# Seventh stage: reciprocal row sums go through memory by SyncE's transfers in place of matmuls

## The chip, the cores and the metric

The kernel runs on one core of a Trainium2 chip, as one program of eight stages that follow one another with a barrier between them. The time is that of the whole program on the device, in microseconds (us). The change lies in the seventh stage alone.

## What is computed

`x` has 4 batches of 512 tokens with 256 values. Each stage adds a layer's output to it. The seventh is `x = x + _L3_xattn_ref(_layernorm(x), ctx_1024, mask, ...)`:

```python
scale = DIM_HEAD ** (-0.5)          # DIM_HEAD = 64, HEADS = 16
xn = layer_norm(x, ln_g, ln_b)
cn = layer_norm(context, cln_g, cln_b)
q = (xn @ Wq).reshape(b, n, HEADS, DIM_HEAD).transpose(0, 2, 1, 3) * scale
k, v = jnp.split(cn @ Wkv, 2, axis=-1)
sim = jnp.einsum('bhid,bjd->bhij', q, k) + mask[:, None, :, :]
attn = jax.nn.softmax(sim, axis=-1)
out = jnp.einsum('bhij,bjd->bhid', attn, v)
out = out.transpose(0, 2, 1, 3).reshape(b, n, INNER) @ Wout
val, gate = jnp.split(xn @ W1, 2, axis=-1)
out = out + jax.nn.silu(gate) * val @ W2
```

The softmax is divided late: the exponentials are weighed with `v` first, and each query's result is then multiplied by the reciprocal of its row sum.

## The kernel before

`parallel_attention_stage` handles the four batches in turn. For each: `head` (turning the normalised tokens and context, keys, values), `projections` (queries and the gated layer), the attention loop, then the output matmuls (`w2`, then `wout`).

Attention is cut into 64 units (`UNITS`) of one head and 128 queries; four units form a group, two heads by two blocks of queries. Every engine walks over step numbers `u` in an order written out by hand; the `LAG_` numbers say how many steps behind its scores a unit is worked on. Below, a step is named by `u % 4`.

- TensorE: at even steps the scores of two units (L3337, L3340, into PSUM banks 0 to 2; they wait until the bias of two units earlier is done, `biased_ready`, in `scores`); every step the transposes of unit u - 3 (L3350); at step 0 the weigh of the group that began 8 steps earlier (L3366) and behind it `spread_inv` (L3379).
- VectorE: each step the bias, mask addition with row maximum (L3562, an operation of its own, shown as CUSTOM_DVE_ANT_0); at step 0 behind it the copy of one unit's transposes (L3573); the reciprocals of four units' row sums at step 2 (`invert`, L3537); the scaling at step 3 (`scale`, L3544). During batches 0 to 2, at step 3 and ahead of the bias, pieces of the next batch's three layer norms.
- ScalarE: each step the exponential with the row sum (L3466, `total`), three of four transposes' copies (L3475), and `keep` (L3454).
- GpSimd: splits scaled results into two 16-bit parts (`parts`), and prepares the eighth stage's weights (L3090 to L3108), with transfers of its own.
- SyncE: issues the context's load and the mask's load (1 MB) of the next batch (L3202, L3205).

Row sums and reciprocals lie one query to a partition (`inv`, 128 x 4 a group); the weighed results lie one head value to a partition, queries along the row. So the reciprocals must become rows, repeated over 64 partitions per head. `spread_inv` does it with four matmuls, a reciprocal column repeated 64 times against the identity, into the second half of the weigh's bank; `keep` copies that to `inv_cols`, two buffers deep.

At a batch's end TensorE's order is: last weigh, last spread, 24 matmuls of `w2`, then both halves of the next batch's turned tokens (L155, `xn`). Their bank is claimed with a wait on the scalings:

```python
if n % RING < 2 and b:
    pe.wait_ge(scaled, b * GROUPS - 1 + n % RING)
```

## Time and profile before

| | us |
|---|---|
| median of 3 runs | 1930.45 |
| lowest and highest run | 1927.8, 1932.68 |
| the profiled execution, span | 1931.2 |
| TensorE busy in the span (matmuls) | 1597.2 (83%) |
| VectorE busy | 1039.7 (54%) |
| ScalarE busy | 853.4 (44%) |
| GpSimd busy | 526.6 (27%) |

PE is TensorE (PEld its weight loads), DVE VectorE, ACT ScalarE, POOL GpSimd, SP SyncE. A matmul record counts fp32 matmuls twice, and neighbouring ones overlap, so their starts say more than their durations. "Idle before <- X" is what the engine waited for; "issue" stands where the profile shows no releaser.

### The profile page before, as it was taken

The numbers are of one execution on the slowest core, as the hardware profiler recorded it, in microseconds if no ns is written. First come the engines' busy times: TensorE is split into PE (matmuls) and PEld (weight loads), VectorE is DVE, ScalarE is ACT, GpSimd is POOL, SyncE is SP. The second block draws the span as 40 slices with busy tenths as digits, with TensorE's granted clock in tenths as the row PEclk, the third lists the DMA queues.
The fourth block names the chain that finished last, engine by engine and source line by source line (L and its number), as shares of the span: only waits on it lengthen the run. The fifth ranks groups of instructions, "written<-read, shape, count | busy, mean of one in ns | idle before, by whom it ended". The sixth has DMA issues, their size and how long they took to land. (4 is left out here: it accounts for less than half of the span.)

```text
span 1931.2 us, 30471 instructions
## 1 busy us (share of the span) xinstructions
PE 1597.2 (83%) x10571; PEld 1046.1 (54%) x10574; DVE 1039.7 (54%) x2723; ACT 853.4 (44%) x1773; POOL 526.6 (27%) x566
## 2 busy tenths in 40 slices
PE   5999537783569958994899999999999963999994
PEld 2233237561246525773466655746756643888883
DVE  6543465557764164336685477378456546444443
ACT  2767303133512110232577377367557711555551
POOL 2000100001241016342337008206504505233321
PEclk8999866895889979997899999999999986999997
DMA  3000200201070112786114004203302213677775
GB/s 125 1 1 1 69 11 1 87 1 45 1 256 21 39 46 96 212 239 226 50 52 145 25 1 140 80 1 105 127 1 70 83 48 106 237 237 231 236 229 168
DMA packets 90976, 185.89 MB, mean 96 GB/s; under 512 B 10560, under 2 KB 56512, under 8 KB 90504
## 3 DMA queue, kind: packets, MB, share of 16 engines
q1 hardware_dynamic: 73320, 125.85, 20.1%
q0 software_dynamic: 17536, 58.51, 8.9%
q8 instruction: 67, 1.10, 0.2%
q14 instruction: 53, 0.43, 0.1%
HBM read 146.01 MB, written 44.40 MB: 99 GB/s over the span
## 5 line engine op out<-in xcount | busy, mean ns | idle before, releaser
L3466 ACT ACTIVATE l3x_prob<-l3x_biased,l3x_neg_max 128x512 f32<-128x512 f32 x256 | 183.8, 721 | 38.8 <-DVE l3x_neg_max L3562 35.4
L3562 DVE CUSTOM_DVE_ANT_0 l3x_biased<-ps,l3x_mask 128x512 f32<-128x512 f32 x256 | 173.6, 682 | 14.5 <-PE ps L3340 8.5
L2921 PE MATMUL ps<-l3f_x_hi,l3f_w 128*128 128x256 f16 x1012 | 171.3, 274 | 3.8 <-DVE l3f_x_lo L3048 2.4
L402 ACT ACTIVATE l0x_prob<-ps 128x1024 f32<-128x1024 f32 x128 | 122.6, 1027 | 79.5 <-PE ps L347 79.5
L3350 PE MATMUL ps<-ident,l3x_prob 128*128 128x128 f32 x1024 | 143.4, 284 | 1.4 <-ACT l3x_prob L3466 1.4
L2921 PE MATMUL ps<-l3f_x_lo,l3f_w 128*128 128x256 f16 x506 | 138.6, 274 | 0.0
L3475 ACT ACTIVATE l3x_probT<-ps 128x512 f32<-128x512 f32 x192 | 112.3, 587 | 44.1 <-PE ps L3350 43.8
L3366 PE MATMUL ps<-l3x_probT,l3x_v 128*64 128x256 f32 x1024 | 124.6, 385 | 5.0 <-ACT l3x_probT L3475 5.0
L3350 PEld LDWEIGHTS ps<-ident,l3x_prob 128*128 128x128 f32 x1024 | 112.6, 143 | 28.2 <-issue 22.4
L3037 DVE TENSOR_TENSOR l3f_h<-l3f_silu,ps 128x256 f32<-128x256 f32 x115 | 48.3, 421 | 140.6 <-ACT l3f_silu L2986 140.6
L2921 PEld LDWEIGHTS ps<-l3f_x_hi,l3f_w 128*128 128x128 f16 x1012 | 99.5, 98 | 18.6 <-issue 4.3
L2935 PE MATMUL ps<-l3f_w,l3f_h_hi 128*128 128x256 f16 x552 | 96.2, 274 | 0.0
L2879 POOL DMA_INDIRECT y_rows<-l3f_y,l3f_y_no x46 | 45.4, 988 | 181.3 <-ACT l3f_y L2995 174.3
L3366 PEld LDWEIGHTS ps<-l3x_probT,l3x_v 128*64 128x64 f32 x1024 | 67.8, 136 | 47.3 <-issue 12.0
L3573 DVE COPY l3x_probT<-ps 128x512 f32<-128x512 f32 x64 | 44.2, 691 | 89.6 <-PE ps L3350 88.8
L3337 PE MATMUL ps<-l3x_k_hi,l3x_q 128*128 128x512 f16 x256 | 78.2, 388 | 13.0 <-DVE l3x_neg_max L3562 12.8
L2986 ACT ACTIVATE l3f_silu<-ps 128x256 f32<-128x256 f32 x138 | 52.7, 382 | 81.8 <-PE ps L2921 80.2
L3263 PE MATMUL ps<-l3x_x_hi,l3x_w 128*128 128x512 f16 x256 | 81.9, 381 | 0.0
L3106 POOL TENSOR_TENSOR l3x_raw_parts<-l3x_raw,l3x_raw_parts 128x1088 f16<-128x1088 f32 x32 | 72.2, 2256 | 2.7
L367 PE MATMUL ps<-l0x_prob,l0x_v 128*32 128x512 f32 x512 | 68.0, 604 | 3.0 <-DVE l0x_oT L456 2.5
L3440 ACT ACTIVATE l3x_q<-ps 64x512 f16<-64x512 f32 x64 | 37.8, 591 | 60.4 <-PE ps L3263 60.0
L3234 POOL CAST l3x_o_hi<-l3x_o 128x256 f16<-128x256 f32 x64 | 28.1, 438 | 131.7 <-DVE l3x_o L3544 131.7
(619 smaller groups left out, 3609.1 us busy)
## 6 DMA issues: line engine op xcount, KB each, us to landing
l3f_w<-l3f_parts SPq DMA_DIRECT2D x23, 1408.0 KB, 6.7
l3f_w<-l3f_parts SPq DMA_DIRECT2D x23, 768.0 KB, 6.6
l3x_raw<-in_l3f_weights POOLq DMA_DIRECT2D x32, 544.0 KB, 4.0
l3f_parts<-l3x_raw_parts POOLq DMA_DIRECT2D x32, 544.0 KB, 3.2
l2f_w<-in_l2f_w SPq DMA_DIRECT2D x46, 256.0 KB, 3.2
xs_rows<-in_blank_rows SPq DMA_DIRECT2D x1, 5934.0 KB, 25.3
l2f_xs<-xs_rows SPq DMA_DIRECT2D x23, 258.0 KB, 3.4
l2f_y_in<-y_rows SPq DMA_DIRECT2D x8, 512.0 KB, 7.0
```

The source lines that it names most:

```text
L367: last = nc.tensor.matmul(ps[r:r + 32, AV_BANK, :], values[:, b % 2, j, 4 * g + head, :, :], probs[:, head, :], start=(j == 0 and at == 0) ...
L402: nc.scalar.activation(prob[:, n % KEPT, 2 * h:2 * h + 2, :], ps[:, bank:bank + 2, :], ACT.Sigmoid, scale=0.25).then_inc(prob_ready, 1)
L2921: last = nc.tensor.matmul(ps[:, f % RING, g * N:(g + 1) * N], w13[:, i, part, c * 2 * F + at:c * 2 * F + at + P], x[:, i, c, :], start=(n ...
L2935: last = nc.tensor.matmul(ps[:, 4 + i, j * D:(j + 1) * D], hT[0:m, i, f, j * P:(j + 1) * P], w2[0:m, i, part, f * D:(f + 1) * D], start=(n ...
L3106: G.tensor_tensor(lo, raw, hi, ALU.subtract).then_inc(self.lo_made, 1)
L3263: last = nc.tensor.matmul(out, a, b, start=(begin and n == 0), stop=(end and n == len(passes) - 1))
L3337: nc.tensor.matmul(ps[:, (u + i) % 3, :], q2[:, 2 * hp + i, tile], k_hi[:], start=True, stop=False)
L3350: last = nc.tensor.transpose(ps[:, turned_bank(unit), s * P:(s + 1) * P], prob[:, unit % 4, s * P:(s + 1) * P], core.ident[:])
L3366: last = nc.tensor.matmul(ps[rows, av_bank(group), 0:HALF].rearrange("p (j q) -> p j q", j=2), v[:, s, :], probT[:, group % 2, :, i, s * P ...
L3466: nc.scalar.activation(prob[:, unit % 4, :], biased[:, unit % 4, :], ACT.Exp, scale=-1.0, bias=neg_max[:, u // 4, u % 4:u % 4 + 1], accum_ ...
L3475: nc.scalar.activation(prob_slot(made), ps[:, turned_bank(made), :], ACT.Copy).then_inc(copied[0], 1)
L3562: V.tensor_tensor_reduce(out=biased[:, unit % 4, :], in0=ps[:, u % 3, :], in1=mask[:, u % 8 // 2, :], scale=-1.0, scalar=3.0e38, op0=ALU.a ...
```

## The change

The reciprocals are written with their four units as rows (`inv_rows` in memory, 4 x 128 values a group), one word at a time, and read back as 2 rows of 256 values, each repeated over 64 partitions, into `inv_cols`, now four buffers deep with one semaphore each. SyncE issues both transfers of a group and waits for the write before the read. `spread_inv` and `keep` are gone. `invert` moves from step 2 to step 1 and the scaling from step 3 to step 1, two steps later than before (`LAG_R` 13 for 11). SyncE's order per batch becomes: next context, groups 0 to 14, next mask, group 15.

```diff
--- before.py
+++ after.py
@@ -3132,7 +3132,8 @@
     GROUPS = UNITS // 4
     HALF = S // 2
 
-    LAG_T, LAG_ACT, LAG_DVE, LAG_O, LAG_S, LAG_R = 3, 2, 3, 8, 9, 11
+    LAG_T, LAG_ACT, LAG_DVE, LAG_O, LAG_R = 3, 2, 3, 8, 13
+    KEPT = 4
     HEAD = 2 * DC + 2
     RING = HEAD + HP
 
@@ -3170,7 +3171,7 @@
         o = st.sb("o", [P, 8, HALF])
         neg_max, total = st.sb("neg_max", [P, GROUPS, 4]), st.sb("total", [P, GROUPS, 4])
         inv = st.sb("inv", [P, GROUPS, 4])
-        inv_cols = st.sb("inv_cols", [P, 2, HALF])
+        inv_cols = st.sb("inv_cols", [P, KEPT, HALF])
         raws = {"wq": (wq, biased[:].rearrange("p a b -> p (a b)")),
                 "w1": (w1, probT[:].rearrange("p a b c d -> p (a b c d)")),
                 "wout": (wout, prob[:].rearrange("p a b -> p (a b)")), "w2": (w2, o[:].rearrange("p a b -> p (a b)"))}
@@ -3186,7 +3187,9 @@
         both_full, silu_ready, hidden_ready = st.sem("both_full"), st.sem("silu_ready"), st.sem("hidden_ready")
         scores_full, biased_ready, exp_done = st.sem("scores_full"), st.sem("biased_ready"), st.sem("exp_done")
         turned, weighed = st.sem("turned"), st.sem("weighed")
-        inv_ready, inv_spread, inv_kept, scaled = (st.sem(n) for n in ("inv_ready", "inv_spread", "inv_kept", "scaled"))
+        inv_ready, inv_out, scaled = (st.sem(n) for n in ("inv_ready", "inv_out", "scaled"))
+        inv_spread = [st.sem(f"inv_spread{i}") for i in range(KEPT)]
+        inv_rows = dram["inv_rows"]
         copied = [st.sem("probT_by_act"), st.sem("probT_by_vector")]
         block = st.block()
 
@@ -3212,11 +3215,27 @@
                 source = dram[f"l3x_{n}"].rearrange("(c p) n -> p c n", p=P)
                 sp.dma_start(raw.rearrange("p (c n) -> p c n", c=source.shape[1]), source).then_inc(raw_in[n], 16)
             masks(0)
-            for b in range(1, B):
-                sp.wait_ge(ring_full, (b - 1) * RING + 2 * DC)
-                context(b)
-                sp.wait_ge(biased_ready, b * UNITS)
-                masks(b)
+
+            def spread(group):
+
+                sp.wait_ge(inv_ready, group + 1)
+                sp.dma_start(inv_rows[group].rearrange("u q -> q u"), inv[:, group % GROUPS, :], allow_slow_non_contiguous=True
+                             ).then_inc(inv_out, 16)
+                if group >= KEPT:
+                    sp.wait_ge(scaled, group - KEPT + 1)
+                sp.wait_ge(inv_out, 16 * (group + 1))
+                src = bass.AP(tensor=inv_rows.tensor, offset=group * 2 * HALF, ap=[[HALF, 2], [0, HD], [1, HALF]])
+                sp.dma_start(inv_cols[:, group % KEPT, :], src).then_inc(inv_spread[group % KEPT], 16)
+
+            for b in range(B):
+                if b + 1 < B:
+                    sp.wait_ge(ring_full, b * RING + 2 * DC)
+                    context(b + 1)
+                for g in range(GROUPS):
+                    if g == GROUPS - 1 and b + 1 < B:
+                        sp.wait_ge(biased_ready, (b + 1) * UNITS)
+                        masks(b + 1)
+                    spread(b * GROUPS + g)
 
         @block.gpsimd
         def _(pool):
@@ -3369,18 +3388,6 @@
                 if s == TT - 1:
                     last.then_inc(weighed, 1)
 
-            def spread_inv(group):
-                pe.wait_ge(inv_ready, group + 1)
-                for j in range(2):
-                    at = HALF + j * P
-                    for i in range(2):
-                        rows = slice(i * HD, (i + 1) * HD)
-                        unit = 2 * j + i
-                        last = nc.tensor.matmul(ps[rows, av_bank(group), at:at + P],
-                                                inv[:, group % GROUPS, unit:unit + 1].to_broadcast([P, HD]), core.ident[:],
-                                                start=True, stop=True, tile_position=(0, i * HD))
-                last.then_inc(inv_spread, 1)
-
             def head(b):
                 return [lambda: (turn(b, xn, 0), turn(b, xn, 1)), lambda: (turn(b, ctx, 0), turn(b, ctx, 1)),
                         lambda: keys(b), lambda: values(b)]
@@ -3395,7 +3402,6 @@
                     if 0 <= u - LAG_O < UNITS and (u - LAG_O) % TT == 0:
                         for n in range(TT):
                             weigh(b, u - LAG_O + n)
-                        spread_inv(b * GROUPS + (u - LAG_O) // TT)
                     if 0 <= u - LAG_T < UNITS:
                         turn_prob(b, u - LAG_T)
                 following = head(b + 1) if b + 1 < B else []
@@ -3447,17 +3453,10 @@
                         high(b, f - 1)
                 high(b, FT - 1)
 
-            def keep(group):
-                act.wait_ge(inv_spread, group + 1)
-                if group >= 2:
-                    act.wait_ge(scaled, group - 1)
-                nc.scalar.activation(inv_cols[:, group % 2, :], ps[:, av_bank(group), HALF:S], ACT.Copy
-                                     ).then_inc(inv_kept, 1)
-
             head(0)
             for b in range(B):
                 projections(b)
-                for u in range(UNITS + LAG_S - 3):
+                for u in range(UNITS + LAG_ACT):
                     unit = b * UNITS + u
                     if u < UNITS:
                         act.wait_ge(biased_ready, unit + 1)
@@ -3473,8 +3472,6 @@
                         if made // 4 >= 2:
                             act.wait_ge(weighed, made // 4 - 1)
                         nc.scalar.activation(prob_slot(made), ps[:, turned_bank(made), :], ACT.Copy).then_inc(copied[0], 1)
-                    if u >= LAG_S and (u - LAG_S) % 4 == 0:
-                        keep(b * GROUPS + (u - LAG_S) // 4)
                 if b + 1 < B:
                     head(b + 1)
 
@@ -3534,14 +3531,16 @@
             def invert(b, g):
                 group = b * GROUPS + g
                 dve.wait_ge(exp_done, 4 * group + 4)
-                V.reciprocal(inv[:, g, :], total[:, g, :]).then_inc(inv_ready, 1)
+                V.reciprocal(inv[:, g, :].rearrange("p (i j) -> p i j", i=2), total[:, g, :].rearrange("p (j i) -> p i j", i=2)
+                             ).then_inc(inv_ready, 1)
 
             def scale(b, g):
                 group = b * GROUPS + g
-                dve.wait_ge(inv_kept, group + 1)
+                dve.wait_ge(weighed, group + 1)
+                dve.wait_ge(inv_spread[group % KEPT], 16 * (group // KEPT + 1))
                 if group >= 8:
                     dve.wait_ge(o_lo_ready, group - 7)
-                V.tensor_tensor(o[:, group % 8, :], ps[:, av_bank(group), 0:HALF], inv_cols[:, group % 2, :], ALU.mult
+                V.tensor_tensor(o[:, group % 8, :], ps[:, av_bank(group), 0:HALF], inv_cols[:, group % KEPT, :], ALU.mult
                                 ).then_inc(scaled, 1)
 
             def attention(b, following):
@@ -3562,7 +3561,7 @@
                         V.tensor_tensor_reduce(out=biased[:, unit % 4, :], in0=ps[:, u % 3, :], in1=mask[:, u % 8 // 2, :],
                                                scale=-1.0, scalar=3.0e38, op0=ALU.add, op1=ALU.min,
                                                accum_out=neg_max[:, u // 4, u % 4:u % 4 + 1]).then_inc(biased_ready, 1)
-                    if u % 4 == 2 and 0 <= u // 4 - 1 < GROUPS:
+                    if u % 4 == 1 and 0 <= u // 4 - 1 < GROUPS:
                         invert(b, u // 4 - 1)
                     t = u - LAG_DVE
                     if 0 <= t < UNITS and copier(t) == 1:
@@ -3717,6 +3716,7 @@
 
     dram["l3f_parts"] = nc.dram_tensor("l3f_parts", (8, P, 2, arrays["l3f_weights"].shape[2]), F16).ap()
     slots = arrays["spare_after"].size
+    dram["inv_rows"] = nc.dram_tensor("inv_rows", (B * 16, 4, P), F32).ap()
     dram["xs_rows"] = nc.dram_tensor("xs_rows", (slots, D + 2), F32).ap()
     dram["xn_rows"] = nc.dram_tensor("xn_rows", (B * S, D), F32).ap()
     dram["y_rows"] = nc.dram_tensor("y_rows", (2 * B * S + slots, D), F32).ap()
```

VectorE, one ordinary group, before (ISA 128x512 is the bias, 128x1 its maximum's read):

```order
807 L3562 ISA l3x_biased,l3x_neg_max<-ps,l3x_mask 128x512
808 L3562 ISA l3x_neg_max 128x1
809 L3562 ISA l3x_biased,l3x_neg_max<-ps,l3x_mask 128x512
810 L3562 ISA l3x_neg_max 128x1
811 L3537 RECIPROCAL l3x_inv<-l3x_total 128x4
812 L3562 ISA l3x_biased,l3x_neg_max<-ps,l3x_mask 128x512
813 L3562 ISA l3x_neg_max 128x1
814 L3544 TENSOR_TENSOR l3x_o<-ps,l3x_inv_cols 128x256
815 L3562 ISA l3x_biased,l3x_neg_max<-ps,l3x_mask 128x512
816 L3562 ISA l3x_neg_max 128x1
817 L3573 COPY l3x_probT<-ps 128x512
```

and now, from the bias of step 1:

```order
806 L3561 ISA l3x_biased,l3x_neg_max<-ps,l3x_mask 128x512
807 L3561 ISA l3x_neg_max 128x1
808 L3534 RECIPROCAL l3x_inv<-l3x_total 128x4
809 L3543 TENSOR_TENSOR l3x_o<-ps,l3x_inv_cols 128x256
810 L3561 ISA l3x_biased,l3x_neg_max<-ps,l3x_mask 128x512
811 L3561 ISA l3x_neg_max 128x1
812 L3561 ISA l3x_biased,l3x_neg_max<-ps,l3x_mask 128x512
813 L3561 ISA l3x_neg_max 128x1
814 L3561 ISA l3x_biased,l3x_neg_max<-ps,l3x_mask 128x512
815 L3561 ISA l3x_neg_max 128x1
816 L3572 COPY l3x_probT<-ps 128x512
```

The scaling (TENSOR_TENSOR) stood behind the bias of step 3 and now stands between those of steps 1 and 2, the reciprocal just ahead of it.

SyncE, from batch 0's attention to the next, before:

```order
140 L3202 DMA l3x_ctx<-in_ctx 128x4x256
141 L3205 DMA l3x_mask<-in_mask 128x4x512
142 L3202 DMA l3x_ctx<-in_ctx 128x4x256
143 L3205 DMA l3x_mask<-in_mask 128x4x512
144 L3202 DMA l3x_ctx<-in_ctx 128x4x256
145 L3205 DMA l3x_mask<-in_mask 128x4x512
```

and now, around the end of batch 0:

```order
169 L3222 DMA inv_rows<-l3x_inv 128x4x1
170 L3228 DMA l3x_inv_cols<-inv_rows 128x1x256
171 L3208 DMA l3x_mask<-in_mask 128x4x512
172 L3222 DMA inv_rows<-l3x_inv 128x4x1
173 L3228 DMA l3x_inv_cols<-inv_rows 128x1x256
174 L3205 DMA l3x_ctx<-in_ctx 128x4x256
175 L3222 DMA inv_rows<-l3x_inv 128x4x1
176 L3228 DMA l3x_inv_cols<-inv_rows 128x1x256
```

The mask now stands between the last two groups' transfers, where it had nothing but the context's beside it.

TensorE, the last two groups of batch 0, before:

```order
745 L3366 MATMUL ps<-l3x_probT,l3x_v 64x256 x8
746 L3379 MATMUL ps<-ident,l3x_inv 64x128 x4
747 L3350 MATMUL ps<-ident,l3x_prob 128x128 x12
748 L3366 MATMUL ps<-l3x_probT,l3x_v 64x256 x8
749 L3379 MATMUL ps<-ident,l3x_inv 64x128 x4
750 L3263 MATMUL ps<-l3x_w,l3x_h_hi 128x256 x2
```

and now:

```order
731 L3385 MATMUL ps<-l3x_probT,l3x_v 64x256 x8
732 L3369 MATMUL ps<-ident,l3x_prob 128x128 x12
733 L3385 MATMUL ps<-l3x_probT,l3x_v 64x256 x8
734 L3282 MATMUL ps<-l3x_w,l3x_h_hi 128x256 x2
735 L3282 MATMUL ps<-l3x_w,l3x_h_lo 128x256
```

The spreading matmuls behind each weigh are gone; the last weigh is followed by the `w2` matmuls at once.

## Rows read from the trace of the kernel before

**Rows 1.** Stretches: us, busy time of each engine (instructions), clock, DMA

```profile
961.80:1063.50 101.70, 97.72 (x769) 61.08 (x770) 72.33 (x219) 78.38 (x194) 55.08 (x65) 0.98 0.28 94
```

**Rows 2.** Timeline, ordinary group: start, duration, engine, line, [idle before]

```profile
1494.15 0.43 DVE L3544 TENSOR_TENSOR l3x_o<-ps,l3x_inv_cols 128x256 f32<-128x256 f32 x1 [0.24 <-ACT l3x_inv_cols L3454]
...
1494.50 0.68 DVE L3562 CUSTOM_DVE_ANT_0 l3x_biased<-ps,l3x_mask 128x512 f32<-128x512 f32 x1
...
1496.47 1.09 PE L3350 MATMUL ps<-ident,l3x_prob 128*128 128x128 f32 x8
...
1497.17 0.69 DVE L3573 COPY l3x_probT<-ps 128x512 f32<-128x512 f32 x1 [1.98 <-PE ps L3350]
...
1497.40 0.59 PE L3337 MATMUL ps<-l3x_k_hi,l3x_q 128*128 128x512 f16 x2
...
1497.78 0.68 DVE L3562 CUSTOM_DVE_ANT_0 l3x_biased<-ps,l3x_mask 128x512 f32<-128x512 f32 x1
...
1498.25 0.86 PEld L3350 LDWEIGHTS ps<-ident,l3x_prob 128*128 128x128 f32 x8 [0.23 <-issue]
...
1498.49 0.69 DVE L3562 CUSTOM_DVE_ANT_0 l3x_biased<-ps,l3x_mask 128x512 f32<-128x512 f32 x1
...
1499.11 0.08 DVE L3562 DVE_READ_ACCUMULATOR2_ANT l3x_neg_max<- 128x1 f32 x1
...
1499.20 0.66 DVE L3562 CUSTOM_DVE_ANT_0 l3x_biased<-ps,l3x_mask 128x512 f32<-128x512 f32 x1
...
1499.31 0.13 PEld L3337 LDWEIGHTS ps<-l3x_k_hi,l3x_q 128*128 128x128 f16 x2 [0.20 <-issue]
...
1500.18 1.95 PE L3366 MATMUL ps<-l3x_probT,l3x_v 128*64 128x256 f32 x16
...
1501.96 0.61 PE L3379 MATMUL ps<-ident,l3x_inv 128*64 128x128 f32 x8
...
1502.50 0.86 PEld L3350 LDWEIGHTS ps<-ident,l3x_prob 128*128 128x128 f32 x8 [0.17 <-issue]
```

**Rows 3.** Instruction groups, 965-1560 us: count | busy, mean ns | idle

```profile
L3379 PE MATMUL ps<-ident,l3x_inv 128*64 128x128 f32 x512 | 38.8, 273 | 0.0
...
L3454 ACT ACTIVATE l3x_inv_cols<-ps 128x256 f32<-128x256 f32 x64 | 24.0, 375 | 8.8 <-PE ps L3379 8.8
```

**Rows 4.** TensorE's timeline: weighs around a layer norm piece, batch 0

```profile
1000.74 1.95 PE L3366 MATMUL ps<-l3x_probT,l3x_v 128*64 128x256 f32 x16
...
1007.64 1.95 PE L3366 MATMUL ps<-l3x_probT,l3x_v 128*64 128x256 f32 x16
```

**Rows 5.** SyncE's timeline, stage five: stores, then loads waiting for them

```profile
630.86 0.62 SPq L1638 DMA_DIRECT2D delay_rows<-l2x_gain  x2
632.60 1.77 SPq L1642 DMA_DIRECT2D l2x_circulant<-delay_rows  x4
```

**Rows 6.** Packets of all DMA queues, 630.8 to 632.6 us

```profile
DMA packets 16, 0.02 MB, mean 9 GB/s; under 512 B 8, under 2 KB 8, under 8 KB 16
```

**Rows 7.** Issue to landing of the load of `l3x_gains` (128x32 bytes)

```profile
DMA to landing us min/median/max: 1.6/1.6/1.6
```

**Rows 8.** Issue to landing of the four loads of `l3x_mask`

```profile
DMA to landing us min/median/max: 5.2/5.4/13.3
```

**Rows 9.** The page on the queue of SyncE's transfers, whole span

```profile
q1 hardware_dynamic: 73320, 125.85, 20.1%
```

**Rows 10.** Timeline, end of batch 0: mask, last reciprocal, next transposes

```profile
1056.11 0.37 SPq L3205 DMA_DIRECT2D l3x_mask<-in_mask  x1
...
1059.68 0.17 DVE L3537 RECIPROCAL l3x_inv<-l3x_total 128x4 f32<-128x4 f32 x1
...
1065.59 1.04 PE L155 MATMUL ps<-ident,l3x_xn 128*128 128x128 f32 x8
```

**Rows 11.** TensorE's timeline as batch 1's attention starts

```profile
1123.30 0.59 PE L3337 MATMUL ps<-l3x_k_hi,l3x_q 128*128 128x512 f16 x2 [2.18 <-DVE l3x_neg_max L3562]
```

**Rows 12.** Stretches right behind it, columns as in rows 1

```profile
1124.80:1128.20 3.40, 3.33 (x15) 1.82 (x14) 2.00 (x7) 2.99 (x8) 0.00 (x0) 0.55 0.00 0
```

## The prediction

> **What bounds the kernel now.** I read three views of the seventh stage, in this order: the stretches of the stage, one ordinary group of four units engine by engine, and the end of one batch. The page's chain that ended last does not reach this stage. In the stretch of one batch's attention the reader is to see that TensorE is busy 97.7 of 101.7 us [rows 1]: whatever leaves TensorE could shorten it. But "busy" hides a race. One group lasts 6.03 us from transpose to transpose (1496.47 to 1502.50) [rows 2]. Follow VectorE in it: its copy at 1497.17 waited 1.98 us for TensorE's transpose of 1496.47; then come the bias of step 1 (1497.78), the bias of step 2 (1498.49, its maximum out at 1499.11 + 0.08 = 1499.19) and only then TensorE's next score pair, whose weights load at 1499.31 after 0.20 us idle. Scores of step 0 wait for the bias of step 2 (`biased_ready` in `scores`). The view calls this idle "issue"; the distance of 0.12 us behind the maximum tells me it is that wait. The score pair behind the first two transposes came 0.93 us after them (1496.47 to 1497.40), this one's weights 1.06 us after its two (1498.25 to 1499.31), so TensorE alone would need about 0.2 us less per group. So the loop that sets the pace is: transpose, copy, bias 1, bias 2, scores, weigh, spreading matmuls, transpose. It crosses VectorE.
>
> **What goes from TensorE.** The spreading matmuls are 256 (512 records), 64 groups of them [rows 3]. In a group they hold the next transpose back from 1501.96 to 1502.50, 0.54 us; about 0.10 of it is the short pause that TensorE also shows between narrow and full-width tiles (the 0.17 us idle load at 1502.50, and 0.23 before 1498.25 behind the 64-row scores), which then stands behind the weigh instead. I take 0.44 us a group, at most 0.54. ScalarE's 64 copies of 0.37 us go too, 24 us [rows 3]; no chain below runs over them, so I cost them at nothing.
>
> **What comes onto the path.** The scaling (0.42 us, 64 of them, no fewer) moves from step 3 to step 1. At step 3 it stood between bias 3 and bias 0, on which nothing waited. At step 1 it stands between bias 1 and bias 2, inside the loop above. Its price: a scaling followed by a bias takes 0.35 us from start to start (1494.15 to 1494.50) [rows 2], and the reciprocal that now precedes it starts with the bias's last read and delays the next bias by nothing (1498.49 to 1499.20 is 0.71, the same as 1497.78 to 1498.49). So bias 2 comes about 0.33 us later, and the scores, the weigh and the next transpose with it. A group in the loop gains 0.44 - 0.33 = 0.11 us, not 0.44. TensorE then idles about half a microsecond a group before those scores.
>
> Count: per batch, the first weigh has no scaling behind it yet (first scaling at step 13), a full 0.44; the spreads of the last three groups lie where the wait for bias 2 is over, 3 x 0.44 (the chain there is spread, transpose, copy, exponential or weigh); the 12 periods between gain 0.11 each, 1.3. In three batches two of these are held by VectorE's layer norm pieces (6.90 us from weigh to weigh) [rows 4]: VectorE is full there, its work per group is the same in another order, gain 0. Sum: 4 x (0.44 + 1.32) + (12 + 3 x 10) x 0.11 = 7.0 + 4.6 = 11.6 us of gain.
>
> **The new transfers in the steady loop.** Per group SyncE writes 4 x 128 single words and reads 128 rows of 1 KB. Nothing like the write is in the trace; the nearest below is the write of 8 KB to memory: two issued from 630.86, the next instruction, which waits for both, at 632.60, 1.74 us later, SyncE's waking included [rows 5]. The gains table, 128 rows of 32 bytes, landed 1.6 us after issue [rows 7]. I take 1.7 us for the write; from above I allow 5.4, what the mask's 512 rows of 2 KB take [rows 8]. The read: how many of the 16 DMA engines serve it? From the reciprocal to the scaling are now 8 units, two periods of about 5.9 = 11.8 us. Hidden, even with the write at 5.4.
>
> The Trainium skill (DMA: Bandwidth & Descriptors, "Why a DMA increments its semaphore by 16 and not by 1") says that the number of engines is the largest up to 16 that divides the slowest dimension on both sides. By that the read gets 2; the packets of the 8 KB writes agree. If it didn't hold here, the boundary stall below would vanish and the time would be rival one's.
>
> **The end of a batch.** Here cover ends. The order of SyncE's transfers is: read of group 14, the next mask (1 MB), write of group 15, read of group 15. TensorE's second pair of transposes for the next batch waits for the scaling of group 15 (`claim`: n % RING = 1), and it stands behind only 24 short matmuls. The transposes start at 1065.59, the second pair's half of them 0.43 us later, 1066.02 [rows 10]. Two spreads fewer: TensorE wants it at 1066.02 - 0.88 = 1065.1. The supply: mask issued 1056.11 before, landed 5.2 to 5.4 us later (13.3 was the stage's first) [rows 8, 10]. Now it goes at about 1056.6 (bias 63 is 0.33 later, and the read of 14 is issued first), and on two engines it stands behind the 3.1 us of that read: 1056.6 + 5.3 + 3.1 = 1065.0. The write of 15 (reciprocal at 1059.68 - 0.44 [rows 10], issued by 1059.5) lies behind it on those engines; I give it and SyncE's waking 0.4 us, 1065.4; read 4.7, 1070.1; scaling 0.42, 1070.5. TensorE stands 5.4 us; some overlap of neighbouring transfers on a ring is likely, I take 5.0. Three boundaries: 15 us. The last batch has no mask and 72 matmuls more as cover: nothing. Bounds: 0 (16 engines: 1056.6 + 5.3 = 1061.9, then 0.4, 2.0 and 0.42, 1064.7, in time) and 9 us each (write at 5.4 instead of 1.7).
>
> **The clock.** A wait of 2.18 us before 1123.30 was followed by a stretch of 3.4 us at a granted clock of 0.55, nearly the lower level of 1.2 GHz [rows 11, 12]. A stand of 5 us at full clock should bring the same: TensorE then does 1.7 us less work in 3.4 us. Three times: 5 us, at least 0.
>
> **Sum.** -11.6 + 15 + 5 = +8.4 us. The profiled execution has a span of 1931.2 us, 0.75 over the median 1930.45; from the median: 1938.9, about 1939.
>
> **Rivals.** One: the read gets all 16 engines, or the mask's tail doesn't hold the last write back. For it: the trace shows the narrow spreading for a store, not for a repeated read. Against: both sides' shape. Time 1930.5 - 11.6 = 1919. Two: the "issue" idle is TensorE's own and the scaling's place costs nothing. For it: the view doesn't name VectorE. Against: the 0.12 us distance, and the label returns in every group. Then 64 x 0.44 = 28 us go and 20 come back: 1922; with rival one also, 1902. Three, slower: single-word writes to memory are slow. If one cost 250 ns instead of some 10, 32 per engine are 8 us, the round trip 6.4 + 8 = 14.4 us against 11.8: VectorE waits before bias 2 in each group, the period becomes 7.2 us, (7.2 - 5.9) x 50 = 65 us, and the boundaries grow by 8 us each: 1939 + 65 + 24, about 2028. It decides from a write of about 7.1 us (11.8 - 4.7); below that only the boundary grows, three times its excess (at 4 us: 1939 + 3 x 2.3 = 1946). For it: nothing in the trace stores words. The Trainium skill (the same page, "Specifications") says that transfers below 512 bytes are done as read-modify-write; no run here shows its price yet.
>
> **Chances.** Main case 0.60, own range 1931 to 1950 (stall 3 to 7 us a boundary, clock 0 to 5): two thirds of it over +0.3%, the rest within. Rival one 0.12, rival two 0.12, both 0.04, slow words 0.09, of which half over 1953; rest 0.03. A measurement can tell about 0.3%, 5.8 us, from no change. Faster 0.25, within 0.25, slower 0.50. The range, 1915 to 1953, leaves out both rivals together, the far slow words and the main case's tail, under 0.2.
>
> **What would show it.** In the profile after: weigh to weigh about 5.9 us in ordinary groups (5.6 or less says rival two, over 6.2 slow words); 0.4 to 0.6 us of wait before the step-0 scores, on the bias; the read landing at 4 to 5 us (2 says rival one), the write under 2.5; at each boundary a wait of 3 to 7 us before the transposes of `xn`, on the scaling, and a granted clock under 1.0 right behind it. Wrong would be: scalings waiting for SyncE inside the loop, or output stretches still full.

## The result and the profile after

| | median | lowest to highest | profiled span | mean granted clock |
|---|---|---|---|---|
| before | 1930.38 us | 1927.80 to 1932.68 (4 runs) | 1931.2 us | 0.91 |
| after | 2239.37 us | 2232.76 to 2243.87 (4 runs) | 2241.2 us | 0.85 |

The changed kernel takes 1.160 times the time of the one before (95% interval 1.157 to 1.163): 309 us more, where 8 us more were predicted, within 1915 to 1953. The first view to read is the stretches. From the first bias of a batch to its last scaling, then to the next batch's first bias (columns as in [rows 1]), the kernel after:

```profile
960.20:1141.60 181.40, 107.62 (x664) 60.47 (x664) 72.36 (x220) 75.08 (x177) 55.66 (x65) 0.83 0.44 68
1141.60:1201.00 59.40, 58.01 (x348) 36.17 (x348) 27.67 (x42) 21.45 (x36) 1.07 (x2) 0.95 0.03 10
1201.00:1388.00 187.00, 115.35 (x664) 62.65 (x664) 70.58 (x220) 75.35 (x177) 55.51 (x65) 0.79 0.41 65
```

and the same of the kernel before:

```profile
961.90:1063.90 102.00, 98.12 (x773) 61.43 (x774) 72.73 (x219) 78.29 (x193) 55.48 (x65) 0.98 0.28 96
1063.90:1122.50 58.60, 57.23 (x369) 36.39 (x367) 27.78 (x44) 21.51 (x36) 1.18 (x3) 1.00 0.05 16
```

Attention to the last scaling grew by 79 us in batch 0 and 85 in batch 1; what lies between the batches grew by 0.8. The four batches give 318 us, and 9 us come back behind the last one, so the stage holds all of it. Of the 180 us, 26 to 29 are a batch's end (last bias to last scaling; 8 before). TensorE was busy in 96% of the stretch and is now in 59%, with 109 instruction records fewer. The DMA share rose from 0.28 to 0.44 while the bytes per second fell from 96 to 68 GB/s, so the packets of other transfers last longer. The waits by cause, in the stage, columns: engine, line, what it waited for, us in total, times, longest:

```profile
PE ps L3356 <- DVE l3x_neg_max L3561: 195.0, 55, 9.4
...
DVE l3x_o L3543 <- issue: 173.7, 37, 8.5
...
DVE l3x_o L3543 <- DMA l3x_inv_cols<-inv_rows: 102.7, 16, 12.9
```

The scaling (L3543) stood 276 us. The row "issue" is the same wait: in 52 of the 64 groups the scaling starts about 0.1 us after its read has landed. The write issued behind that read lands at almost the same time, so in the timeline below the scaling starts 0.15 us before SyncE's next read. TensorE's scores (L3356) wait for the bias behind the scaling. On SyncE's own queue:

```profile
SPq L3226 <- DMA inv_rows<-l3x_inv: 573.6, 60, 13.9
...
SPq L3228 <- DMA inv_rows<-l3x_inv: 33.6, 4, 9.5
```

That is 607 us in 64 waits, 9.5 us for each write of 2 KB. SyncE's timeline, at the first write of the stage and in the steady state:

```profile
966.90 0.37 SPq L3222 DMA_DIRECT2D inv_rows<-l3x_inv  x1
975.04 0.69 SPq L3228 DMA_DIRECT2D l3x_inv_cols<-inv_rows  x1
...
1049.06 0.51 SPq L3228 DMA_DIRECT2D l3x_inv_cols<-inv_rows  x1
1049.62 0.47 SPq L3222 DMA_DIRECT2D inv_rows<-l3x_inv  x1
1059.11 0.51 SPq L3228 DMA_DIRECT2D l3x_inv_cols<-inv_rows  x1
```

A lone write takes 8.1 us (966.90 to 975.04); a turn of write, wait and read is 10.05 us (1049.06 to 1059.11), where a group took 6.0. The engines beside it in that turn:

```profile
1048.91 0.42 DVE L3543 TENSOR_TENSOR l3x_o<-ps,l3x_inv_cols 128x256 f32<-128x256 f32 x1 [8.19 <-DMA l3x_inv_cols<-inv_rows]
...
1050.09 1.01 PE L3356 MATMUL ps<-l3x_k_hi,l3x_q 128*128 128x512 f16 x2 [8.58 <-DVE l3x_neg_max L3561]
...
1051.57 3.68 PE L3385 MATMUL ps<-l3x_probT,l3x_v 128*64 128x256 f32 x16
...
1058.96 0.42 DVE L3543 TENSOR_TENSOR l3x_o<-ps,l3x_inv_cols 128x256 f32<-128x256 f32 x1 [1.58 <-DMA l3x_inv_cols<-inv_rows]
```

The weigh behind a stand of 8.58 us takes 3.68 us; in [rows 2] it took 1.95. Where do 8.1 us go? The packets between 966.9 and 975.0 (busy digits of 40 slices, 0.2 us each, then counts):

```profile
DMA  0000370000009000000000000000009000000000
...
DMA packets 530, 0.02 MB, mean 2 GB/s; under 512 B 528, under 2 KB 528, under 8 KB 528
```

The words are moved between 967.8 and 968.2 (the digits 3 and 7; the two nines are loads of instructions), and then nothing of the write shows for nearly 7 us until it counts as landed. The busy time of its own packets tells nothing of that wait.

The end of batch 0, SyncE, then VectorE and TensorE:

```profile
1122.86 0.47 SPq L3208 DMA_DIRECT2D l3x_mask<-in_mask  x1
1123.38 0.51 SPq L3222 DMA_DIRECT2D inv_rows<-l3x_inv  x1
1136.33 0.51 SPq L3228 DMA_DIRECT2D l3x_inv_cols<-inv_rows  x1
```

```profile
1141.13 0.42 DVE L3543 TENSOR_TENSOR l3x_o<-ps,l3x_inv_cols 128x256 f32<-128x256 f32 x1 [10.91 <-DMA l3x_inv_cols<-inv_rows]
...
1141.70 1.09 PE L155 MATMUL ps<-ident,l3x_xn 128*128 128x128 f32 x4 [10.71 <-DVE l3x_o L3543]
```

Write to read 12.95 us behind the mask, read to scaling 4.8 us. It is 4.7 to 4.8 us at the end of all four batches, where no write follows the read; in the middle of a batch, where one does, 5.7 to 13 us.

### The profile page after: what moved, and what is told of

It reads as the page before. It is cut to its first block and busy times, and to the rows that moved or that the text cites. A ratio compares the mean times of both kernels' runs of the same rounds, so it can differ in the third digit from the quotient of the medians.

```text
span 2241.2 us, 29520 instructions
## 1 busy us (share of the span) xinstructions
PE 1659.1 (74%) x10062; PEld 1047.5 (47%) x10062; DVE 1036.3 (46%) x2723; ACT 841.1 (38%) x1709; POOL 526.1 (23%) x566
## 5 line engine op out<-in xcount | busy, mean ns | idle before, releaser
L3356 PE MATMUL ps<-l3x_k_hi,l3x_q 128*128 128x512 f16 x256 | 90.1, 439 | 195.2 <-DVE l3x_neg_max L3561 195.0
L3385 PE MATMUL ps<-l3x_probT,l3x_v 128*64 128x256 f32 x1024 | 177.7, 508 | 36.9 <-DVE l3x_o L3543 36.9
L3543 DVE TENSOR_TENSOR l3x_o<-ps,l3x_inv_cols 128x256 f32<-128x256 f32 x64 | 26.8, 419 | 276.3 <-issue 173.7
L3385 PEld LDWEIGHTS ps<-l3x_probT,l3x_v 128*64 128x64 f32 x1024 | 91.0, 181 | 106.2 <-issue 79.7
L3356 PEld LDWEIGHTS ps<-l3x_k_hi,l3x_q 128*128 128x128 f16 x256 | 20.4, 100 | 211.9 <-issue 106.2
```

Of the source, the lines that this page charges most:

```text
L3356: nc.tensor.matmul(ps[:, (u + i) % 3, :], q2[:, 2 * hp + i, tile], k_hi[:], start=True, stop=False)
L3385: last = nc.tensor.matmul(ps[rows, av_bank(group), 0:HALF].rearrange("p (j q) -> p j q", j=2), v[:, s, :], probT[:, group % 2, :, i, s * P ...
```

## The experiments

My theory after the result, **words**: the write of 512 single words is slow by itself and SyncE's turn round it sets the pace. Rival **read**: the read on two engines is what lasts. Rival **count** against **place**: the number of words, or where they lie. The median of the kernel before was 1930.9 to 1933.3 us in the five comparisons.

**One. The words beside the kernel before** (spreading matmuls kept).

```
+ def write(group):     # SyncE, once a group
+     sp.wait_ge(inv_ready, group + 1)
+     sp.dma_start(inv_rows[group].rearrange("u q -> q u"), inv[:, group % GROUPS, :], ...).then_inc(inv_out, 16)
+     sp.wait_ge(inv_out, 16 * (group + 1))
```

> The kernel before, with the spreading matmuls and ScalarE's copies as they are, and beside them SyncE's write of the 4 x 128 single words of each group, each waited for by SyncE and by nobody else. In the kernel after a lone write took 8.1 us from issue to the next instruction of SyncE. Theory words (the write itself is slow, in its acknowledgement, whoever runs beside it): one write takes 8.0 to 8.6 us here too, issue to issue at least 8.1 although a reciprocal is there every 6.0 us; SyncE falls some 35 to 40 us behind per batch; the time stays within 6 us of 1930, since nobody waits. Theory company (the write is quick alone and is slow because of the reads around it): 2 to 4 us a write, time 1930. Theory contention (the words slow every other transfer and instruction): over 1945.

2020.6 us, ratio 1.046 (1.044 to 1.048). From a write to SyncE's next instruction it took 8.4 us at least and up to 13.4, so it is slow in any company. "Nobody waits" was wrong: SyncE itself comes late. The masks cost VectorE

```profile
DVE l3x_biased L3575 <- DMA l3x_mask<-in_mask: 31.1, 3, 14.6
```

and what follows the last attention took 43 us longer, the last write having gone out at 1643.8 us, long after it. Only 18 us lie in the four attentions. So this run priced mostly SyncE's delay, not the words.

**Two. The same, for every second group**, so that SyncE is never late.

```
- for g in range(GROUPS):
-     write(b * GROUPS + g)
+ for g in range(0, GROUPS - 2, 2):
+     write(b * GROUPS + g)
```

> The kernel before, and beside it the write of 512 adjacent words for every second group only (7 writes a batch, 28 in all), so that SyncE is never late for a mask or for the next stage. Nobody waits for these writes. Theory blocking (while the words are taken every other transfer stands, POOL's loads and the loading of instructions too): scattered waits in the attention, 4 to 15 us in all, 1935 to 1945, and POOL's load of 544 KB lands up to 8 us later than its 4.0 us. Theory harmless beside other work: 1929 to 1934.

1933.5 us, ratio 1.001 (1.000 to 1.003): harmless, though POOL's loads of 544 KB landed in 9.6 us (median; 4.0 before). Blocking other transfers costs this kernel nothing while nothing waits for them. The loss is in waiting for the words.

**Three. Fewer, larger pieces** in the kernel after.

```
- inv_rows[group].rearrange("u q -> q u")
+ inv_rows[group].rearrange("a b -> (a b)").rearrange("(q u) -> q u", u=4)
```

> The kernel after, but the 512 words of a group go to memory as 128 pieces of 16 bytes, in the order in which they lie; the turning into rows is left out, so the scaling uses the sums of other queries. All waits, the read and the order are those of the kernel after. Theory words (512 single-word descriptors are what is slow): a quarter of the pieces, the write takes 3 us or less from issue to the read's issue, SyncE's turn is under 4.5 us and hidden, weigh to weigh 5.9 to 6.1 us, and the time is what the prediction worked out for a short write, 1939, between 1925 and 1955. Theory read (the read of 128 KB on two engines and SyncE's two waits set the pace, whatever the write is): scalings still wait for the read in every group, over 2100. Theory bytes (any transfer to memory that is waited for on the chip takes 8 us): 2239.

1956.3 us, ratio 1.012 (1.011 to 1.014), just over my 1955. SyncE's wait for the write, against 573.6 us above:

```profile
SPq L3226 <- DMA inv_rows<-l3x_inv: 214.4, 60, 9.7
```

Write to read is 1.41 us where nothing else runs, scaling to scaling 5.79 and 5.87 in turn. 283 of the 309 us hang on the single words. The batch ends (last bias to the next batch's first) were longer than I had them: 76.5, 77.3 and 82.3 us.

**Four. The read on 16 engines**, words kept.

```
- src = bass.AP(..., offset=group * 2 * HALF, ap=[[HALF, 2], [0, HD], [1, HALF]])
+ for i in range(2):
+     src = bass.AP(..., offset=(group * 2 + i) * HALF, ap=[[0, HD], [1, HALF]])
```

> The kernel after with the read cut into two, each of one row repeated 64 times, so that by the shape each spreads over 16 engines instead of 2. Theory words: SyncE still waits 8.1 to 9 us for each write before it can issue the read, its turn per group is about 8.3 + 0.5 + 2 x 0.5 = 9.8 us against 10.1 now, so the time falls by 64 x 0.3 to 64 x 1 us at most: 2175 to 2225. Theory read: the time falls under 2000. The read that has no write behind it (the last of a batch) should take 2.0 to 2.7 us from its issue to the scaling, against 4.7 in the kernel after; if it stays at 4.7, the shape does not decide it.

2295.3 us, ratio 1.188 (1.186 to 1.190): slower by 56, where both theories had it faster. Most of it is SyncE's own issuing, which stands in the turn: its 128 reads took 76 us to issue against 33 for 64, its writes 39 against 30, and it waited 618 us for writes against 607. The 64 KB landed in 2.5 us at best, and read to scaling was 3.2 to 4.5 us at the batches' ends, against 4.7 to 4.8. I had put it at 2.0 to 2.7, but it did not stay at 4.7, so the shape does decide the number of engines. Rival read falls.

**Five. Does SyncE's serial turn set the pace?** ScalarE issues the writes on its own queue, none waiting for the one before.

```
+ def write(group):     # ScalarE, behind its work of step 1
+     act.wait_ge(inv_ready, group + 1)
+     act.dma_start(inv_rows[group].rearrange("u q -> q u"), inv[:, group % GROUPS, :], ...).then_inc(inv_out[group % KEPT], 16)
```

> The kernel after with the writes of words issued by ScalarE on its own queue, one per group, none waiting for the one before; SyncE waits for the write of its group and issues the read as before. Theory chain (SyncE's one-at-a-time turn of write, wait, read, 10 us a group, sets the pace; the writes themselves can overlap): a group then needs reciprocal to scaling 8.1 to 10 (write) + 0.5 + 4.7 to 9 (read) = 14 to 19 us, over two periods 7 to 9.5 us a period, so 2239 - 64 x (0.7 to 3) = 2050 to 2195. Theory memory (neighbouring words are taken at one rate for the whole core, 8 us a group whoever issues them): the pace stays at 9.5 us or more, 2220 or more. Theory cover (SyncE's turn is the only fault and with it gone all is hidden): under 1960.

2231.1 us, ratio 1.155 (1.150 to 1.159): hardly less. The scalings of a batch are 10.4 us apart on average, as in the kernel after, but unevenly, mostly from 6 to 23 us. My chain theory falls: overlapping the writes gains next to nothing, since reads issued while words are pending land only after 5 to 23 us. It looks as if the words were taken at one rate for the whole core, with the reads behind them, but no run proves it.

**Six. Number or place?** Ten forms of one write per group beside the kernel before, in turn.

```
 0: dst rows[group].rearrange("u q -> q u")     # 512 words, 4 bytes apart
 1: dst rows[group, 0:1].rearrange("u q -> q u")  # 128 words, 4 bytes apart
 2: dst apart[group, :, :, 0]                    # 512 words, 64 bytes apart
 # then 16- and 128-byte pieces; in the second kernel words n = 2, 4, 8 words apart, 8-byte pieces, 16 words:
    flat[0:512 * n].rearrange("(q u n) -> q u n", u=4, n=n)[:, :, 0]
```

> The kernel before, and beside it SyncE writes one transfer per group to memory in five forms in turn, each waited for by SyncE alone: (0) 512 words, neighbours in memory, (1) 128 words, neighbours, (2) 512 words, each 64 bytes from the next, (3) 128 pieces of 16 bytes, (4) 16 pieces of 128 bytes. Issue to issue where a reciprocal is already there, or issue to landing. Known: form 0 takes 8.1 us at least, form 3 takes 1.45 us. Theory neighbours (words that share a line of memory are taken one after the other, 13 ns each): form 1 takes 1.4 + 128 x 0.013 = 3.0, form 2 under 2.5. Theory single word (each word costs 13 ns in the memory wherever it lies, a piece of 16 bytes hardly anything): form 1 3.0, form 2 8.1. Theory count (the number of pieces, whatever they hold): form 1 1.5, as form 3, form 2 8.1. Form 4: 1.3 to 1.5 in all.

> The kernel before with one transfer per group beside it, as in forms, in five other forms: 512 words, each (0) 8, (1) 16, (2) 32 bytes from the next; (3) 128 pieces of 8 bytes, neighbours; (4) 16 words, neighbours, so that each of 16 engines writes one word and all of them share 64 bytes. In forms a write of 512 or of 128 neighbouring words took 7.7 to 13 us and one of 512 words 64 bytes apart 2.6 to 6.4. Theory neighbours (words that share a line of memory wait for one another, and it is this chain that lasts, not the number of words): form 4 takes 7 us or more although it is 16 words; the time of forms 0 to 2 falls in steps with the distance, from about 8 us to under 3. Theory number and place (what counts is the number of words that an engine or the memory holds): form 4 under 2 us.

Each of the two kernels ran once (1950.9 and 1935.3 us) and is used for its landings alone. SyncE's timeline in the first, forms 1 and 2 with little else running:

```profile
1463.88 0.32 SPq L3225 DMA_DIRECT2D inv_rows<-l3x_inv  x1
1471.54 0.53 SPq L3228 DMA_DIRECT2D inv_apart<-l3x_inv  x1
```

and issue to landing (min/median/max) in the second: the 512 words 8, 16 and 32 bytes apart together, then 128 pieces of 8 bytes, then 16 words:

```profile
DMA to landing us min/median/max: 3.0/3.7/6.6
```
```profile
DMA to landing us min/median/max: 2.8/3.5/4.8
```
```profile
DMA to landing us min/median/max: 1.3/1.3/3.3
```

Shortest time from issue to landing, or to SyncE's next instruction, of each form (that of the first row in the kernel after, where the write with nothing ahead of it took 8.1; beside the kernel before it was 9.4):

| form | shortest |
|---|---|
| 512 words, 4 bytes apart | 7.5 us |
| 128 words, 4 bytes apart | 7.7 us |
| 512 words, 8, 16, 32, 64 bytes apart | 3.3, 3.0, 3.1, 2.6 us |
| 128 pieces of 8 bytes; of 16 bytes | 2.8; 1.4 us |
| 16 pieces of 128 bytes | 1.5 us |
| 16 adjacent words, one per engine | 1.3 us |

The medians order alike: 9.6 us for the first row in the kernel after, 3.7, 3.5 and 1.3 in the views above. So place, not number: 128 adjacent words last as long as 512, and 512 words 8 bytes apart need 3.3. (These also go out in another order; with the order of the kernel after, experiment seven, 8 bytes apart took 3.1 at best.) But not as I had put it: none of my three theories had 128 adjacent words over 3.0 us, and 16 engines, by the shape, with one word each into the same 64 bytes take 1.3 us, so it isn't the sharing of a line by itself. In both slow forms each of the 16 engines, by the shapes, has eight or more words to write, and the words lie side by side in memory; which of them one engine writes, and why that waits, is not shown.

**Seven. The distance alone, in the kernel after**: words 8 bytes apart, rows read back 2 KB long; then also on 16 engines.

```
- sp.dma_start(inv_rows[group].rearrange("u q -> q u"), ...)
+ sp.dma_start(inv_rows[group, :, :, 0].rearrange("u q -> q u"), ...)
- V.tensor_tensor(o[...], ps[...], inv_cols[:, group % KEPT, :], ALU.mult)
+ V.tensor_tensor(o[...], ps[...], inv_cols[:, group % KEPT, :, 0], ALU.mult)
```

> The kernel after, complete, with the same 512 single words a group written 8 bytes apart instead of 4 (the rows are read back twice as long, 2 KB with a gap behind each word, and VectorE reads every second word; three buffers instead of four). The number of pieces, their size, the waits and the order are those of the kernel after; the read is 256 KB instead of 128. Alone a write of this form landed in 3.3 us at least and 3.3 to 6.4 in company. Theory distance (adjacent words are what blocks the memory path): SyncE's turn per group 3.3 to 6 + 1 us and the read 6.2 to 8 us, 10 to 14.5 us from reciprocal to scaling against 11.6 of cover, so most groups at 5.8 us, batch ends at 76 to 85 us: 1950 to 1995. Theory number (512 words a group cost what they cost): 2200 or more.

> spaced8 with the read cut in two, each spread over 16 engines as in read16. In spaced8 (2157) the write landed in 3.1 us at best but mostly in 7.5, because it was issued right behind the read of the group before, and that read holds two engines for 5.5 us; the read of 256 KB on two engines took 7.1 us to the scaling. Theory distance: with the read on 16 engines (64 KB a piece, 3 to 3.5 us) write and read take 3.3 + 1.0 + 3.5 = 8 us of the 11.6 of cover, the words no longer block, the pace is 5.8 us and the time 1935 to 1965; against read16 (2295 us), which differs only in the distance of the words and the length of the rows, that is a gain of over 300. Theory number: 2150 or more, as spaced8.

2156.6 us (1.116) and 2016.6 us (1.043); the first lies between my two theories. It was not clean: the doubled read alone took 7.1 us to the scaling, and the next words stand behind it on its two engines. The second differs from experiment four in the distance, a longer read and one buffer fewer, and is 279 us faster. SyncE's waits for the write, that kernel and the one with pieces of 16 bytes of experiment nine:

```profile
SPq L3231 <- DMA inv_rows<-l3x_inv: 324.2, 61, 9.8
```
```profile
SPq L3226 <- DMA inv_rows<-l3x_inv: 101.8, 60, 4.0
```

5.3 us a write against 1.7: my 1935 to 1965 was too low. Words 8 bytes apart are still slow in this company, of which reads twice as long are a part.

**Eight. The prediction's two prices without any transfer.** The scaling alone moved in the kernel before; then no spreading at all (the division left out), with the scaling at its old and at its new place.

```
- LAG_T, LAG_ACT, LAG_DVE, LAG_O, LAG_S, LAG_R = 3, 2, 3, 8, 9, 11
+ LAG_T, LAG_ACT, LAG_DVE, LAG_O, LAG_S, LAG_R = 3, 2, 3, 8, 9, 13
- if u % 4 == 2 and 0 <= u // 4 - 1 < GROUPS:
+ if u % 4 == 1 and 0 <= u // 4 - 1 < GROUPS:
  # the other two kernels:
- spread_inv(b * GROUPS + (u - LAG_O) // TT)
- keep(b * GROUPS + (u - LAG_S) // 4)
```

> The kernel before with the reciprocal and the scaling at step 1 of a group as in the kernel after, nothing else: spreading by matmuls and ScalarE's copy stay. Prediction's step: the scaling then stands between the biases of step 1 and step 2, in the loop that sets the pace, 0.33 us a group in some 45 groups: 15 us, so 1945, between 1940 and 1950, with an idle of 0.3 to 0.6 us more before the step-0 scores. Rival two of the prediction: VectorE is not in the loop, the place costs nothing: 1930, between 1927 and 1933.

> The kernel before without the spreading matmuls and without ScalarE's copies; the division by the row sums is left out (the scaling multiplies by a tile of ones, at its old place, step 3). No transfers are added. Prediction's step: the matmuls are worth 0.44 us in every group that the TensorE loop paces; those are some 50 of 64 (VectorE's layer-norm pieces hold 4 to 5 groups in each of three batches), plus the ends: weigh to weigh 5.55 against 5.99 us, 20 to 24 us in all, 1909 to 1913. If TensorE's time is not what sets the pace: 1930.

> The same (the division left out, no matmuls and no copies for it, no transfers), with the reciprocal and the scaling at step 1 as in the kernel after. Prediction's sum without the transfers: 0.11 us a group in the loop, 0.44 at the ends, 11.6 us: 1919 to 1922, scaling to scaling 5.8 to 5.9 us. Rival two (the place of the scaling costs nothing): the same time as with the scaling at step 3, 1909 to 1913.

1940.0 us (ratio 1.0052, 1.0038 to 1.0065), 1906.5 (0.9863, 0.9842 to 0.9884), 1919.2 (0.9934, 0.9910 to 0.9958). Two neighbouring weighs in each, the period being their distance:

```profile
1492.50 1.95 PE L3366 MATMUL ps<-l3x_probT,l3x_v 128*64 128x256 f32 x16
1498.73 1.95 PE L3366 MATMUL ps<-l3x_probT,l3x_v 128*64 128x256 f32 x16
```
```profile
1474.06 1.95 PE L3366 MATMUL ps<-l3x_probT,l3x_v 128*64 128x256 f32 x16
1479.65 1.95 PE L3366 MATMUL ps<-l3x_probT,l3x_v 128*64 128x256 f32 x16
```
```profile
1481.97 1.95 PE L3366 MATMUL ps<-l3x_probT,l3x_v 128*64 128x256 f32 x16
1487.83 1.95 PE L3366 MATMUL ps<-l3x_probT,l3x_v 128*64 128x256 f32 x16
```

The periods alternate; their means are 6.27, 5.55 and 5.83 us, against 5.99 before. The matmuls are worth 0.44 us a group, the new place costs 0.28 (with and without them), and both together gave 11.7 us (8 to 17 by the interval). Two totals missed: removing the matmuls gave 24 us, a little more than I allowed, and moving the scaling cost 7 us by the medians (7 to 13 by the interval), not 15. In the three batches with layer norm, first to last bias grew by only 1.2, 2.6 and 1.2 us, in the fourth by 3.5: VectorE's full groups there gave part of the price back.

**Nine. The batch's end.** Pieces of 16 bytes, the next mask behind the last group's transfers; then also the read on 16 engines.

```
  for g in range(GROUPS):
-     if g == GROUPS - 1 and b + 1 < B:
-         sp.wait_ge(biased_ready, (b + 1) * UNITS)
-         masks(b + 1)
      spread(b * GROUPS + g)
+ if b + 1 < B:
+     sp.wait_ge(biased_ready, (b + 1) * UNITS)
+     masks(b + 1)
```

> pieces16 (16-byte pieces, the turning into rows left out) with the next mask loaded behind the last group's transfers instead of ahead of them. In pieces16 the distance from the last bias of a batch to the first of the next was 76.5, 77.3 and 82.3 us, against 67.05 before and 65.99 with neither matmuls nor transfers; there the write of group 15 stood 9.2 to 11.2 us behind the mask. Theory mask: the write takes 1.5 us again, the distance falls to 66 to 71 us, and the time by 25 us or so, 1925 to 1938. Theory read (the last read of 4.7 us alone does it): 74 or more, over 1948.

> pieces16_mask_last (16-byte pieces, the turning into rows left out, the mask behind the last group's transfers) with the read on 16 engines. There the distance from the last bias of a batch to the next batch's first was 75.3, 73.2 and 74.9 us against 65.99 without transfers, and the last scaling came 13 to 15 us after the last bias against 6.6. Theory two engines (the reads of the last two groups and the write between them stand behind one another on two engines): 67 to 70 us each, so 18 us less, 1925 to 1935. Theory round trip (write, SyncE's wake, read take what they take at the end of a batch): 73 or more, 1945 or more.

1947.8 us (1.009) and 1926.3 (0.997, 0.995 to 0.999). Last bias to the next batch's first: 75.3, 73.2, 74.9, then 67.2, 67.7, 68.3, where 66.0 is the value without transfers. Moving the mask took 13 us off the three ends together, less than I had put it at (1925 to 1938), reading on 16 engines another 20. Whether these 20 come from the last read itself or from its standing behind the read before it on the same two engines is not separated.

**Ten. A version that beats both.** VectorE turns the reciprocals in blocks of 32 x 32, SyncE writes 16 pieces of 128 bytes and reads on 16 engines, the mask last; the scaling at step 3, a period later than before; then at step 2; then with the last group of each batch spread by matmuls as before.

```
+ V.transpose(turned_inv[:, g % 4, :], inv[:, g % 4, :]).then_inc(inv_turned, 1)
+ for c in range(4):
+     sp.dma_start(inv_rows[group][:, 32 * c:32 * c + 32], turned_inv[32 * c:32 * c + 4, group % 4, :]).then_inc(inv_out, 16)
```

> A version meant to beat both: VectorE turns the reciprocals in blocks of 32 x 32 (one instruction behind the reciprocal, both at step 2 as in the kernel before), SyncE writes 4 x 4 pieces of 128 bytes and reads them back repeated on 16 engines; the scaling stands at step 3, two periods and a half after the reciprocal, and the next mask is loaded behind the last group's transfers. No matmuls and no ScalarE copy for it. Theory words and loop: writes are short (1.5 to 4 us), the round trip of 6 to 9 us is hidden, the pace is that without spreading, 5.55 us, and the batch ends lose 0 to 2 us each: 1909 to 1920. If the transfers as such (128 KB a group on the queues) cost the loop or the batch ends: over 1930.

> turned with the scaling at step 2 instead of step 3 of its period (behind the bias that the next scores wait for, ahead of the next one, and one step further from the weigh that waits for it). In turned TensorE waited 63.8 us in 51 weighs for the scaling, the period was 6.05 us and in the groups with layer norm 8 to 12.8. Theory place: with the slack the pace is 5.55 us, the attention of a batch 88 to 90 us, the batch ends within 3 us of 66.2, so 1905 to 1920, faster than both kernels. If the transfers cost what the matmuls did: 1930 or more.

> turned2, but the last group of each batch is spread by matmuls and ScalarE's copy as in the kernel before, so that nothing at the batch's end waits for a transfer. In turned2 the distance from the last bias of a batch to the first of the next was 72.9, 68.4 and 68.4 us against 66.2 without spreading. Theory: 66.5 to 67.2 each, 8 to 10 us less in all, and 0.44 us a batch back for the matmuls: 1912 to 1916, so 0.8 to 1.0% faster than before. If the batch ends do not change: 1922.

1996.5 us (1.032), 1922.1 (0.995, 0.993 to 0.997) and 1911.1 (0.9899, 0.9879 to 0.9918). The first is far from the 1909 to 1920 I had expected, and lost it to the scaling's place, with TensorE's weigh waiting for it (us in total, times, longest):

```profile
PE ps L3387 <- DVE l3x_o L3549: 63.8, 51, 5.6
```

One step earlier the period is 5.55 us. The last kernel's edit is

```
+ if (u - LAG_O) // TT == GROUPS - 1:
+     spread_last(b)     # four matmuls, then ScalarE's copy, as before
```

With 66.2 us at each of the three batch ends it is 1.0% faster than the kernel before, and leaves nothing out. What each of its changes gives by itself was not measured.

## Why the prediction was wrong

- **The loop and its two prices: right.** Scaling in the loop (rival two falls), 0.44 us right, 0.33 measured as 0.28. The term of -11.6 us measured -11.7; that the two agree so closely is luck, as the interval is 8 to 17 and the two parts missed by themselves (experiment eight).
- **The write: the step that failed.** "I take 1.7 us for the write; from above I allow 5.4", by stores and loads whose pieces were larger, and from it "Hidden, even with the write at 5.4". It is 8.1 us alone and 9.5 in its place. No row I used is a write of single words, so neither end bounded it. Rival three had this case at 0.09, with 8 us for 32 words an engine, near the measured 8.1; "decides from a write of about 7.1 us" fits, as no write of the kernel after was shorter than 7.5. But its mechanism was wrong, so that its 8 us came near is luck: not 250 ns for any word (512 words 8 bytes apart take 3.3 us, and 128 adjacent ones as long as 512), but adjacent words.
- **Rival three's price was wrong too**, 2028 for 2239. It added the write to a read of 4.7 us and shared 14.4 us over two periods, 7.2. But the read does not stay at 4.7: the next group's words follow it 0.55 us later and it lands with them, and the scaling starts 9.9 us after the read's issue (1049.06 to 1058.96). Nothing lets the turns of two groups overlap, so the period is one whole turn, 10 us. I had not asked what is queued behind the read. Experiment five shows that SyncE's order isn't the deeper cause: with it gone the pace is as slow. Of what I had said would show me wrong, "scalings waiting for SyncE inside the loop" is what came.
- **The read by itself: right.** 2 engines, 4.7 us with nothing behind it; on 16 engines each half landed in 2.5 us at best (I had 2.0 for the whole). The rule of the Trainium skill (DMA: Bandwidth & Descriptors, "Why a DMA increments its semaphore by 16 and not by 1") agrees. The same section says that each engine's last increment lands only after its data; the nearly 7 us between the last word packet and the landing fit that.
- **The batch's end: right in kind, too small.** "Three boundaries: 15 us" and 5 for the clock. With a short write (pieces of 16 bytes) they were 10.5, 11.3 and 16.3 us each with the clock, 38 against 20, and these 18 us are what separates 1956 from the predicted 1939. The write behind the mask lasted 9 to 11 us from its issue; my sum gave it 5.9 (1059.5 to 1065.4). The mask itself went out 3.4, 3.5 and 6.4 us after the start of the last bias, where I had 1.2, because SyncE was still waiting for the write of the group before. In the kernel after itself each end is 20 to 22 us longer than before.
- **The clock.** Its term was right: with pieces of 16 bytes the granted clock was 0.58 right behind the stand at the end of batch 0 (1075.9 to 1079.3), and from the second pair of transposes to the next batch's first bias it took 57.8, 58.4 and 59.1 us against 56.4 before, 6 us in all for the 5 of the sum. So it is the stands that were too small, 32 us against 15. What I had not foreseen is the attention itself: in the kernel after, the granted clock there fell from 0.98 to 0.79 to 0.83, as TensorE stood in nearly every group. Weighs at the lower level (3.68 us for 1.95) add to each turn, but no run separates this from the waiting.

## What to carry to other kernels

Before a transfer takes the place of matmuls, look at the smallest piece it moves and at whether single words lie side by side: turn data on chip (the block turn of 32 x 32 left the period at 5.55 us) and move pieces of 16 bytes or more. A write that is waited for has a price that the busy time of its own packets does not show; where the trace has no such transfer, nearest rows of another piece size are no bound, and the range must reach to the case in which the cover fails. And ask of each transfer what is queued behind it, since its landing may be that of its follower.

## What the runs showed of the hardware

- Adjacent single words: 7.7 us at least for 128 of them, 7.5 for 512 (8.1 with nothing ahead); 3.3 us for 512 that are 8 bytes apart; 1.3 us for 16 adjacent words, by the shape from 16 engines. The Trainium skill (DMA: Bandwidth & Descriptors, "Specifications") says that below 512 bytes a transfer is a read-modify-write; that alone does not separate these, all being below.
- While such words are pending, others stand too: POOL's loads of 544 KB landed in 9.8 us (median; 4.0 before, 4.9 with pieces of 16 bytes), and with words from ScalarE's queue a read of 128 KB landed after 5 to 23 us.
- The packets of 512 such words take 0.4 us and are over 1.3 us after the issue; the rest of the 8.1 us is no row of the profile.
- A read issued just ahead of such a write lands with it, 9.8 us after its issue in the turn shown instead of 4.7.
